# Another order of the steps in the dispatch of layer 0: choice and places ahead of sums and norm

### Which function is being tuned?

```python
x = x + ga * attention(h)                      # the product with Wo, and the residual
h = layernorm(x) * (1 + cb) + sb
logits = h @ Wg.T                              # 16 experts
probs = softmax(logits)
topk_w, sel = top_k(probs, 4)
shared = silu(h @ W1s.T) * (h @ W3s.T) @ W2s.T
routed = sum over the 4 chosen experts of topk_w * expert(h)
x = x + gb * (shared + routed)
```

### What does the change do?

Orders of stages within a step are altered on three engines, and nothing that is computed. VectorE has choice and places ahead of the residual and the norm; TensorE's product with Wo is two stages, one for each half of the columns, with the ranks between them; ScalarE makes the first of four sets of rows between the two halves of the attention's result, and splits the shared expert's weights ahead of the first chunk; the chunks of the shared expert begin in step 2 in place of step 3.

```diff
--- before.py
+++ after.py
@@ -867,7 +867,7 @@
         gate_up = lambda i, part: k.PS[:, (2 * i + part) % 3, :]
 
 
-        CHUNKS_AT = {3: (0, 1), 4: (2, 3), 5: (4, 5), 6: (6, 7, 8), 7: (9, 10, 11)}
+        CHUNKS_AT = {2: (0,), 3: (1, 2), 4: (3, 4, 5), 5: (6, 7), 6: (8, 9), 7: (10, 11)}
 
         def steps(*stages):
 
@@ -974,13 +974,14 @@
                     act.wait_ge(s_in, 16 * (b + 1))
                     act.activation(shi[:, b, :], sst, ACT.Copy).then_inc(s_hi, 1)
 
-            def attention_result(b):
-                for m in range(DM):
+            def attention_result(m):
+                def stage(b):
                     act.wait_ge(y_ready, b * DM + m + 1)
                     if b >= 2:
                         act.wait_ge(yT_ready, (b - 1) * 2)
                     act.activation(yf[:, b % 2, m, :], k.PS[:, 4 + m, :], ACT.Identity, scale=k.modc[:, 0, GA, m, b:b + 1],
                                    bias=gabo[:, m, b:b + 1]).then_inc(yf_done, 1)
+                return stage
 
             def columns(b):
                 for m in range(DM):
@@ -1027,8 +1028,8 @@
                 b = ends_before(i, 0)
                 if b is not None:
                     shared_result(b)
-            steps((2, exponential), (0, attention_result), (1, columns), (2, make_rows(0)), (2, make_rows(1)), (FIRST, chunk),
-                  (2, make_rows(2)), (2, make_rows(3)), (REST, chunk), (0, shared_weights))
+            steps((2, exponential), (0, attention_result(0)), (2, make_rows(0)), (0, attention_result(1)), (1, columns), (2, make_rows(1)), (0, shared_weights),
+                  (FIRST, chunk), (2, make_rows(2)), (2, make_rows(3)), (REST, chunk))
             shared_result(B - 1)
 
         @block.vector
@@ -1178,20 +1179,21 @@
                     dve.wait_ge(tT_ready, 1)
                     dve.tensor_copy(d.expert[:], SMALL[0:1, 256:256 + L0_BLOCKS]).then_inc(d.table_done, 1)
                     dve.tensor_copy(d.start[:], SMALL[0:1, 384:384 + L0_BLOCKS]).then_inc(d.table_done, 1)
-            steps((2, center), (1, residual), (2, choose), (1, norm), (2, place), (1, columns_lo), (ALL, chunk), (FIRST, table), (0, shared_weights))
+            steps((2, center), (2, choose), (1, residual), (2, place), (1, norm), (1, columns_lo), (0, shared_weights), (FIRST, table), (ALL, chunk))
             shared_residual(B - 1)
 
         @block.tensor
         def _(pe):
             pe.wait_ge(w_split, 2)
 
-            def products(b):
-                wait(pe, yf_done, b * DM)
-                for m in range(DM):
+            def products(m):
+                def stage(b):
+                    wait(pe, yf_done, b * DM)
                     for q in range(QUADS):
                         last = split3(pe, k.PS[:, 4 + m, :], whi[:, q, m * P:(m + 1) * P], wlo[:, q, m * P:(m + 1) * P],
                                       OT[0][:, b * QUADS + q, :], OT[1][:, b * QUADS + q, :], q == 0, q == QUADS - 1)
                     last.then_inc(y_ready, 1)
+                return stage
 
             def to_rows(kind, b, use, done):
                 wait_turn(pe, kind, b)
@@ -1269,7 +1271,7 @@
                     pe.wait_ge(cols_done, 1)
                     pe.transpose(SMALL[0:1, 256:256 + P], b_e[:, 0:1], k.ident[:])
                     pe.transpose(SMALL[0:1, 384:384 + P], b_row[:, 0:1], k.ident[:]).then_inc(tT_ready, 1)
-            steps((2, gate), (1, lambda b: to_rows("rows", b, b, yT_ready)), (0, products), (2, ranks), (1, columns), (FIRST, table), (ALL, chunk))
+            steps((2, gate), (1, lambda b: to_rows("rows", b, b, yT_ready)), (0, products(0)), (2, ranks), (0, products(1)), (1, columns), (FIRST, table), (ALL, chunk))
             down(CHUNKS - 1)
             to_rows("shared rows", B - 1, 2 * B - 1, zT_ready)
```

### What did one profiled run look like?

The page is one execution under the profiler, slowest core; times in us unless marked ns, Lnnn a source line. Parts: engine busy times, 40 slices in busy tenths (PEclk is TensorE's granted clock), DMA queues, the critical chain, the costliest instruction groups (busy, mean ns, idle before and its releaser), DMA issues. The chain is left out here.

```text
span 1158.3 us, 21505 instructions
## 1 busy us (share of the span) xinstructions
PE 949.4 (82%) x5454; PEld 793.5 (69%) x5454; DVE 740.7 (64%) x1917; ACT 650.5 (56%) x1693; POOL 454.6 (39%) x637
## 2 busy tenths in 40 slices
PE   6671899999997777969999980679899965999992
PEld 2461787888886555748999970458687754888882
DVE  4870798999994676468555534997557763444444
ACT  3562899999993345458666651579643312333331
POOL 3474465666662177603444442576301111100000
PEclk8796899999999777989999995799899976999996
DMA  7066443333322522447343429210142204000004
GB/s 250 12 222 207 127 102 97 91 91 91 91 54 65 183 97 106 156 148 253 121 125 125 125 93 327 72 73 1 28 133 87 69 19 132 28 28 29 28 15 154
DMA packets 112108, 123.15 MB, mean 106 GB/s; under 512 B 46721, under 2 KB 85121, under 8 KB 111897
## 3 DMA queue, kind: packets, MB, share of 16 engines
q1 hardware_dynamic: 102584, 97.89, 28.2%
q0 software_dynamic: 8608, 23.20, 5.3%
q10 hardware_dynamic: 832, 1.05, 0.3%
HBM read 77.73 MB, written 44.35 MB: 105 GB/s over the span
## 5 line engine op out<-in xcount | busy, mean ns | idle before, releaser
L718 ACT ACTIVATE PR<-PS,nmax 128x128 f32<-128x128 f32 (+3 forms) x256 | 135.7, 553 | 9.6 <-DVE nmax L759 8.4
L759 DVE TENSOR_REDUCE nmax<-PS 128x1 f32<-128x128 f32 (+3 forms) x256 | 113.4, 481 | 38.8 <-PE PS L662 33.3
L636 POOL TENSOR_SCALAR PR<-PR,rinv 128x128 f32<-128x128 f32 (+3 forms) x256 | 131.8, 535 | 0.0
L1356 POOL DMA_INDIRECT r_results<-r_y,r_to x79 | 75.8, 960 | 112.9 <-DVE r_to L1411 75.3
L661 PE MATMUL PS<-K,Q 128*128 128x128 f32 (+3 forms) x256 | 83.3, 385 | 30.2 <-DMA Q<-q_parts 29.1
L767 DVE TENSOR_TENSOR PTlo<-PS,PThi 128x512 fp32r<-128x512 f32 (+1 forms) x192 | 103.2, 592 | 2.9 <-ACT PThi L728 2.9
L728 ACT ACTIVATE PThi<-PS 128x512 fp32r<-128x512 f32 (+1 forms) x192 | 96.9, 546 | 4.0 <-PE PS L674 4.0
L674 PE MATMUL PS<-ident,PR 128*128 128x128 f32 x640 | 85.8, 279 | 3.6 <-DVE PTlo L767 3.0
L690 PE MATMUL PS<-PThi,V 128*128 128x512 f32 (+3 forms) x256 | 84.5, 343 | 1.0 <-DVE PTlo L767 0.5
L2423 DVE TENSOR_TENSOR x_h<-PS,x_sg 128x256 f32<-128x256 f32 x68 | 28.9, 425 | 86.6 <-ACT x_sg L2377 86.6
L2377 ACT ACTIVATE x_sg<-PS 128x256 f32<-128x256 f32 x68 | 26.2, 385 | 96.1 <-PE PS L2517 96.1
(11 more groups left out here) (374 smaller groups left out, 3063.0 us busy)
## 6 DMA issues: line engine op xcount, KB each, us to landing
r_xg<-r_sorted SPq DMA_DIRECT2D x79, 129.0 KB
r_wst<-in_routed SPq DMA_DIRECT2D x16, 608.0 KB, 5.4
K<-k_parts SPq DMA_DIRECT2D x120, 64.0 KB, 1.8
v_parts<-vp SPq DMA_DIRECT2D x4, 1024.0 KB, 7.7
V<-v_parts SPq DMA_DIRECT2D x64, 64.0 KB, 2.1
mlp_st<-r_results SPq DMA_DIRECT2D x8, 512.0 KB, 7.6
c_yg<-r_results SPq DMA_DIRECT2D x8, 512.0 KB
mlp_st<-in_up SPq DMA_DIRECT2D x8, 512.0 KB, 3.3
```

What stands on the lines that cost most here:

```text
L636: pool.tensor_scalar(PR[:, e % 4, i, 0:w], PR[:, e % 4, i, 0:w], rinv[:, e % 4, i:i + 1], 1.0, ALU.mult, ALU.mult).then_inc(norm_done, 1)
L718: act.activation(PR[:, e % 4, i, 0:w], k.PS[:, i, 0:w], ACT.Exp, bias=nmax[:, e % 4, i:i + 1], accum_out=rsum[:, e % 4, i:i + 1]).then_inc ...
L759: dve.tensor_reduce(nmax[:, e % 4, i:i + 1], k.PS[:, i, 0:P * (i + 1)], AX_X, ALU.max, negate=True).then_inc(max_done, 1)
L1356: pool.indirect_dma_start(out=d.results, out_offset=bass.IndirectOffsetOnAxis(ap=to[:, i % TO_LANES:i % TO_LANES + 1], axis=0), in_=y[:, i ...
```

### How fast was the old version?

| what | us |
|---|---|
| time, median of three runs (lowest to highest) | 1161.86 (1161.61 to 1163.45) |
| the profiled execution: its own time, its span | 1160.11, 1158.3 |
| TensorE busy over the span | 949.4 (82%) |
| VectorE, ScalarE, GpSimd busy | 740.7, 650.5, 454.6 |
| first product with Wo starts, in the span | 362.45 |
| last transposes of the stage end | 501.16 |
| the next stage's first work | 503.65 |

### What was expected?

TensorE's idle time, hanging on a loop through VectorE, was taken to set the stage's end: 7 + 0.5 - 1.7, about 6 us, on 1161.9 gives about 1168 us. Likeliest 1167.5 us, range 1160 to 1173 us.

### Did it help?

Change in run time: +0.74%.

| | before | changed |
|---|---|---|
| time, median of 10 runs each (us) | 1163.41 (1161.59 to 1167.8) | 1172.45 (1168.4 to 1175.22) |
| ratio, 95% interval | 1 | 1.0074 (1.0056 to 1.0091) |
| the profiled execution: its own time, its span | 1160.11, 1158.3 | 1171.73, 1169.9 |
| first product with Wo starts, in the span | 362.45 | 365.50 |
| last transposes of the stage end | 501.16 | 513.81 |

The ratio is worth 1163.41 x 0.0074 = 8.6 us, the stage 9.6 us. The rest of the profiled spans' difference lies outside the stage, 3.05 us ahead of it and -1.05 us behind it. In the eight kernels profiled here, all alike up to that point, the first product started anywhere from 361.18 to 367.58 us, so what follows goes by the stage's own length. It too is from one execution each, and the spread of repeats was not taken.

What follows compares the result with a forecast made beforehand.

Steps and rivals of the forecast that it cites:

- TensorE sets the stage's end, and its work stays the same, so idle time decides: Whole stage: TensorE's last transposes end it at 501.16 us; with its work unchanged, the end moves by its idle time.
- The norm comes up to 3 us later in each of three steps, about 7 us in all: Steps 2, 3 and 4: VectorE's norm up to 3 us later, TensorE waiting about 2.5 + 2 + 2.5 = 7 us.
- Why the norm is late: the places, 2.6 us a step, and a short wait: VectorE's queue: the places, 2.6 us, go ahead of the norm, and the choice waits some 0.4 us for the exponential.
- The choice costs 0.4 us for the exponential: VectorE: the choice, now directly behind the softmax's centring, waits some 0.4 us for ScalarE's exponential, an estimate.
- The scatters begin 4 us earlier and buy nothing, as they have 14 us to spare: GpSimd: scatters begin about 4 us earlier without gain, as the last is issued 14 us before TensorE's last transposes end.
- Chunk 0 gains nothing, as its weights are split late: 3.5 us of wait for 3.04: Step 2 ahead of the gate: TensorE waits some 3.5 us for chunk 0's split weights instead of 3.04 for low columns.
- The gate behind chunk 0 at the full clock gives 1.7 us back: TensorE's gate behind chunk 0 may run at full clock, not half: from 3.57 us to about 1.9, 1.7 us back.
- The other side of the forecast, a clock that stays up: Earlier ranks and chunk 0 keep TensorE's clock up, outweighing the norm's delay: near 1157 us; faster by over 0.2%, chance 0.14.

### Why was the prediction right, and which of its steps missed?

The main cause is VectorE's new order, and in it the choice ahead of the residual. TensorE's transposes wait in each step for VectorE's norm, and GpSimd's root waits for the variance behind the residual. With the new order of VectorE's choice, residual, places and norm alone in the kernel before, the kernel took 1.0070 times the time of before, and the stage 146.68 us in place of 138.71; the whole change made it 148.31 us and 1.0074 times. With the choice alone moved ahead of the residual the stage took 147.75 us and the kernel 1.0080 times. In the changed kernel the stage stayed at 148.54 us with the places alone put behind the norm, and took 142.72 us with the choice put behind the residual too.

- *TensorE sets the stage's end, and its work stays the same, so idle time decides.* Right here: TensorE's idle time rose from 26.08 to 36.81 us, the stage by 9.6 us, the kernel by 8.6 us. It does not hold for every kernel of this family. With VectorE's order put back TensorE spent 108.16 us out of idle in place of 112.63, at a mean granted clock of 0.86 in place of 0.83, so 8.5 us more of idle made the stage only 4.0 us longer.
- *The norm comes up to 3 us later in each of three steps, about 7 us in all.* Right in direction and for steps 2 and 4: the wait for the norm rose by 2.2 us in step 2 (1.48 to 3.69), and the waits for ranks and norm together by 2.5 us in step 4. For step 3 it said 2 us and 5.2 us came. This is the mis-sized term. It counted 0.4 us for the exponential; in step 3 VectorE waited 2.26 us for it, since chunk 0, the first piece of the shared expert's work and now in step 2, had put two copies of rows and a table load of 1.28 us ahead of it on ScalarE. With the table of chunks put back alone, TensorE idled 3.15 us in step 3 in place of 7.21. The Trainium skill, "ScalarE: Activation LUTs", section "What ACT_TABLE_LOAD costs", has 1283 ns for such a load, and the trace agrees (1.28 us); it adds a drain of 1380 ns to it, and of that this trace shows nothing: the copy ahead ended at 416.80 us, the load began at 416.82 and the exponential at 418.11.
- *Why the norm is late: the places, 2.6 us a step, and a short wait.* This is the step where the number came out better than the reason. The places do run ahead of the norm in the changed kernel, 2.6 us of them in step 2, but putting them back gave nothing: the waits for the norm fell by 5.2 us in all, and chunk 0's wait rose from 3.45 to 7.39 us, as ScalarE's copies of rows wait for the places and stand ahead of the split. In the kernel before, where the choice was moved too, they cost 3.2 us up to the gate of batch 3 (96.9 us against 93.7 us with the choice alone moved) and nothing in the stage: the waits for the norm grew by 2.0, 2.0 and 1.3 us, and in step 2 the wait for the low columns fell by 1.5, as the places had stood ahead of those. The places ahead of the norm with the choice left behind the residual were not tried.
- *The choice costs 0.4 us for the exponential.* Underrated, and it is the larger part. It had covered GpSimd's root but for 0.33 us in step 3; moved alone ahead of the residual it uncovered 0.32 us for the exponential and 1.12 to 1.16 us for the root in each step, 3.6 us up to that gate, and its stage was as long (147.75 us) as with both moved. In the changed kernel, with the places behind the norm, moving it back took the stage from 148.54 to 142.72 us, 2.0 us of it idle time and 3.9 us the same work at a higher granted clock (0.86 against 0.83). That the sum came near with the costs charged to the places is in part luck; the time of 1172.45 us lies 0.55 us inside the upper end of the range.
- *The scatters begin 4 us earlier and buy nothing, as they have 14 us to spare.* The first scatter came 3.0 us earlier, counted from the first product with Wo, and bought nothing. But GpSimd's queue runs scatters and roots in one order, and in the kernel before it had no idle time between its first and its last scatter but 0.2 to 0.3 us ahead of each issue. In the changed kernel it waited 12.40 us in the middle of batch 0's scatters for a root's input, and its last scatter was issued 14.3 us later than before, counted in the same way, and 9.7 us ahead of the last transposes. The last scatter was indeed not the limit, but that is the wrong slack to look at. ScalarE refills four row buffers and waits in each for the scatter of the batch before. With the choice alone moved that wait was 4.71 us, a silu stood behind it, and TensorE lost 3.62 us. In the changed kernel neither wait appeared. The earlier places are not why: with them put back neither wait appeared either, and with the chunks put back alone both did (4.70 and 3.21 us).

```profile
424.72 1.04 POOL L945 TENSOR_TENSOR o_rs<-o_var,mhalf 128x4 f32<-128x4 f32 x1 [12.40 <-DVE o_var L1059]
```

- *Chunk 0 gains nothing, as its weights are split late: 3.5 us of wait for 3.04.* Right: 3.45 us. With the chunks put back alone the stage was 1.3 us shorter than the changed one, and by the ratios the kernel 2.7 us faster (1.0051 against 1.0074, with intervals that overlap).
- *The gate behind chunk 0 at the full clock gives 1.7 us back.* It took 2.22 us in place of 3.57, so 1.3 us, as the mean granted clock was 0.81 in it and not 1; over the stage, TensorE's time out of idle fell by 1.1 us. The other side of the forecast, a clock that stays up, did not come: idle gaps of 3 to 8 us grew from three to six, and the granted clock over the stage was 0.80, against 0.83 before. From 440 to 455 us it was 0.65 in the changed kernel and 0.84 in the kernel before, whose row stands last here; the two are not at the same point of their work there, and from 395 to 455 us the means are 0.74 and 0.77.

```profile
395.00:410.00 15.00, 7.86 (x29) 5.52 (x28) 9.98 (x31) 6.85 (x10) 7.36 (x7) 0.67 0.69 220
410.00:425.00 15.00, 12.05 (x58) 9.61 (x56) 8.18 (x38) 5.64 (x9) 2.19 (x3) 0.87 0.07 27
425.00:440.00 15.00, 10.74 (x40) 8.49 (x41) 7.94 (x22) 9.15 (x15) 11.75 (x12) 0.77 0.25 89
440.00:455.00 15.00, 4.21 (x32) 3.61 (x30) 12.38 (x52) 3.33 (x5) 8.71 (x10) 0.65 0.19 67
```

```profile
440.00:455.00 15.00, 12.54 (x56) 10.37 (x54) 7.19 (x20) 11.70 (x19) 11.35 (x13) 0.84 0.28 100
```

(Busy time in stretches of the changed kernel, TensorE first, and then one of the kernel before: from 440 to 455 us TensorE worked 4.21 of 15 us in the changed kernel, while VectorE worked 12.38.)

Open: how the 4.0 us divide that the rest of the change costs without VectorE's new order. TensorE idles 8.5 us more there, 4.35 of them at chunk 0's weights (7.39 us, against 3.04 for the low columns before), and works 4.5 us less. Splitting the weights ahead of the copies of rows took 4.8 us off the stage in a kernel with the choice moved and the places behind the norm; in this one it was not tried. That the two halves of the products with Wo are harmless alone was not tried either.

### What carries over to other kernels?

In a loop over several engines with in-order queues, work on the engine that the others wait for belongs behind what they wait for, unless it covers a round trip to another engine: here the choice covered up to 1.5 us a step of waits for ScalarE and GpSimd, and moving it uncovered them. Before moving a stage in one queue, list for each engine what then stands behind a wait in that queue. Here an earlier norm (5.2 us less of waiting) came to nothing, mostly because a copy on ScalarE waited for what had been moved behind that norm, and a later variance made a full queue of scatters late. And the slack of a side engine is read at each buffer's reuse, not at its last instruction.

### What did the runs show of the hardware?

- The gate's 16 small matmuls took 3.56 us at a granted clock of 0.50 (1.2 GHz; kernel before, at 401.06 us) and 1.85 us at 1.00 (2.4 GHz; at 426.71 us), and eight transposes 2.43 us at 0.50 and 1.09 us at 1.00 (changed kernel, at 401.88 and 442.83 us). The three norm waits of 3.69, 4.95 and 7.73 us in the changed kernel were each followed by transposes of 2.43 us, so each cost some 1.3 us beyond itself, an estimate from these lengths.
- A root of four numbers per partition on GpSimd takes 1.04 us and holds VectorE for 1.16 us, where nothing covers it (the kernel with the choice alone moved, step 3).
- Indirect scatters from GpSimd ran at 0.96 us each with 0.30 us between them, 64 of them and two roots in a row in the kernel before, from 401.91 to 486.63 us. In the kernel with the choice alone moved the two roots waited 1.44 and 2.73 us there, and the 49th scatter came 6.0 us later, counted from the first product with Wo.
- The attention ahead of the stage, in which no instruction differs, ended up to 6.4 us apart in the profiled executions (first product at 361.18 to 367.58 us), so single whole times cannot show a difference of 8.6 us well.
